# Moving one rotation step of the query projection from round 2 to round 3 of each head's four score rounds

## The chip, the cores and the metric

The kernel runs on one core of a Trainium2 chip. The metric is the device time of one execution in microseconds (us). A core has TensorE (PE; its weight loads are shown apart as PEld), VectorE (DVE), ScalarE (ACT), GpSimd (POOL) and SyncE (SP, which here only issues DMAs). Each engine works through its own list of instructions in order; they meet at semaphores only.

## The reference

Two transformer layers with adaptive layer norms on x of shape (2, 512, 512). Layer 0 is a 32-head attention with a mixture-of-experts feed-forward, layer 1 is an attention with compressed queries and keys and a LoRA feed-forward. The change lies in layer 1's attention:

```python
q_c = rmsnorm(hidden_states @ w_qa, g_qa)
q = (q_c @ w_qb).reshape(b, s, NH, QK).transpose(0, 2, 1, 3)
q_nope, q_rope = (q[..., :ND], q[..., ND:])
...
q_rope = q_rope * cos + rotate_half(q_rope) * sin
k_rope = k_rope * cos + rotate_half(k_rope) * sin
query = jnp.concatenate([q_nope, q_rope], -1)
key_s = jnp.concatenate([k_nope, k_rope], -1)
scores = jnp.einsum('bhqd,bhkd->bhqk', query, key_s) * scaling
attn = jax.nn.softmax(scores, axis=-1)
out = jnp.einsum('bhqk,bhkd->bhqd', attn, v)
...
return out @ w_o
```

with NH = 32 heads, 2 batches of 512 tokens.

## The kernel before

The key side is folded into the compressed form, so that scores are one contraction over 128 rows (64 compressed, 64 rotary). All products that need precision are done in three matmuls of split operands (high and low parts, `_hi` and `_lo`).

One batch and head is a unit u; there are 64 (`UNITS`). Two units are a couple j (32 couples). A unit has 4 rounds, one per tile of 128 queries, so there are 256 rounds s; every engine has its own loop over s, with u = s // 4. In a round:

- TensorE: `scores(s)` (L1281, three matmuls into one of two score banks; waits until round s − 2's exponential has freed the bank, and at a unit's start for `q_lo`). After it, in rounds with s % 4 == 0, `project(s // 4 + 2)` (L1268, five matmuls, L1275 to L1279, into the one bank `q_bank`): the query projection of the unit after next. Before its first matmul it waits for `qrot` ≥ 3u, that is until all three rotation steps of the unit before it have read `q_bank`. After it, in rounds 1 and 3 of a couple, `context` (L1293) multiplies probabilities with values for the couple two before, and in rounds 5 and 7 `project_out` (L1307), which waits for `cT_lo`.
- VectorE: `row_max(s)` (L1351), which waits for the scores; `row_inv(s − 1)` (L1358, a reciprocal, waits for the exponential of the round before); rotation steps; `turn(s − 3)` (L1366, transposes probabilities within blocks of 32); in round 4 of a couple `cT_lo` (L1402). After 16 couples `evict` and `stats_of` stand between.
- `rotate(u, part)` (L1335) has three parts, each of which reads `q_bank`: part 0 (L1341) and part 1 (L1343) multiply 32 of the partitions by sines and write them 32 partitions away, part 2 (L1346) multiplies all 128 by cosines. Each adds 1 to `qrot`. Part 2 also waits until the unit before has its `q_lo`.
- ScalarE: `exps(s)` (L1429), then `q_round` (L1423) in rounds with s % 4 == 0, a normalization, weight roundings, and one of the 16 DMAs of a unit per round.
- GpSimd: `normalize(s − 1)` (L1488), and in rounds with s % 4 == 3 behind it `q_sum(u + 2)` (L1479), which waits for all three rotation parts and adds them.
- SP: for each unit 12 DMAs (L1254) that collect the transposed blocks, once `turn` of its fourth round is done.

What an engine does within one round and in which order is written out by hand in these loops.

Of the kernel before, what the change touches and what calls it, by code (L numbers as in the profile page):

```python
# [16 lines left out]
TPB = S // P  # L17
# [19 lines left out]
UNITS = 2 * NH  # L37
# [37 lines left out]
def megakernel(nc, a, out):  # L75
# [3 lines left out]
    with ExitStack() as whole:  # L79
# [66 lines left out]
        def tile_stats(dve, t):  # L146

            dve.bn_stats(stats[:, t, :], x[:, t, :]).then_inc(stat_done, 1)
# [227 lines left out]
        with ExitStack() as ph:  # L376
# [95 lines left out]
            with nc.Block() as block:  # L472
                @block.sync
                def _(sp):

                    sp.dma_start(raw_f, fsrc).then_inc(ffn_in, 16)
                    sp.dma_start(raw_e[:, 0:4, :], esrc[:, 0:4, :]).then_inc(ffn_in, 16)
                    sp.dma_start(raw_e[:, 4:8, :], esrc[:, 4:8, :]).then_inc(ffn_in, 16)
# [473 lines left out]
        with ExitStack() as ph:  # L952
# [270 lines left out]
            def ge(eng, s_, v):  # L1223
                if v > 0:
                    eng.wait_ge(s_, v)
# [6 lines left out]
            def norm_ready(eng, s):  # L1232

                if s % TPB == ACT_NORM:
                    eng.wait_ge(norm_act, s // TPB + 1)
                else:
                    eng.wait_ge(norm_pool, s // TPB * (TPB - 1) + s % TPB + 1)

            def pT_ready(eng, u):
                eng.wait_ge(pT_in[u % P_SLOTS], 16 * QD * QD * (u // P_SLOTS + 1))  # L1240

            def by_block(f):

                return f.rearrange("p (t g q) -> p g t q", t=TPB, g=QD)
# [12 lines left out]
            with nc.Block() as block:  # L1257
# [75 lines left out]
                @block.vector  # L1333
                def _(dve):
                    def rotate(u, part):  # L1335

                        lo, hi = slice(KVR, KVR + 32), slice(KVR + 32, P)
                        if part == 0:
                            dve.wait_ge(q_ps, u + 1)
                            ge(dve, qsum, u)  # L1340
                            dve.tensor_tensor(qu[lo, :], q_bank[hi, :], sinq[hi, :], ALU.mult).then_inc(qrot, 1)  # L1341
                        elif part == 1:
                            dve.tensor_tensor(qu[hi, :], q_bank[lo, :], sinq[lo, :], ALU.mult).then_inc(qrot, 1)  # L1343
                        else:
                            ge(dve, qlo_done, u)
                            dve.tensor_tensor(qf[:, :], q_bank[:, :], cosq[:, :], ALU.mult).then_inc(qrot, 1)  # L1346

                    def row_max(s):
                        dve.wait_ge(s_ps, s + 1)
                        ge(dve, exp_done, s - RING + 1)  # L1350
                        dve.tensor_reduce(nmax[:, s % RING:s % RING + 1], s_bank[s % 2][:, :], AX.X, ALU.max,  # L1351
                                          negate=True).then_inc(max_done, 1)

                    def row_inv(s):
                        dve.wait_ge(exp_done, s + 1)
                        if s >= RING:
                            norm_ready(dve, s - RING)
                        dve.reciprocal(rinv[:, s % RING:s % RING + 1], rsum[:, s % RING:s % RING + 1]).then_inc(rinv_done, 1)  # L1358

                    def turn(s):  # L1360

                        u, st = s // TPB, s % TPB
                        norm_ready(dve, s)
                        if st == 0 and u >= T_SLOTS:
                            pT_ready(dve, u - T_SLOTS)
                        dve.transpose(blk[:, u % T_SLOTS, :, :, 32 * st:32 * st + 32].rearrange("p j k q -> p k j q"),  # L1366
                                      prob[s % RING]).then_inc(blk_done, 1)

                    def evict(b):
                        for n in range(TPB):  # L1370
                            dve.wait_ge(o_ps, 2 * HP * (b + 1) - 1 + n // 2)
                            dve.tensor_tensor(o_bank[n][:, :], o_bank[n][:, :], gate[:, 0, b, :], ALU.mult).then_inc(og_done, 1)
                        for n in range(TPB):
                            i = TPB * b + n
                            dve.wait_ge(og_done, i + 1)
                            dve.tensor_tensor(x[:, i, :], o_bank[n][:, :], x[:, i, :], ALU.add).then_inc(x3_done, 1)

                    def stats_of(b):
                        for t in range(TPB * b, TPB * (b + 1)):
                            dve.wait_ge(x3_done, t + 1)  # L1380
                            tile_stats(dve, t)

                    dve.wait_ge(acc_set, 1)
                    for u in (0, 1):
                        for part in range(3):
                            rotate(u, part)
                    for s in range(STEPS):
                        if s < ROUNDS:
                            row_max(s)
                        if 1 <= s <= ROUNDS:  # L1390
                            row_inv(s - 1)
                        if s % TPB == 1 and s // TPB + 2 < UNITS:
                            rotate(s // TPB + 2, 0)
                        if s % TPB == 2 and s // TPB + 2 < UNITS:
                            rotate(s // TPB + 2, 1)
                            rotate(s // TPB + 2, 2)
                        if TURN_LAG <= s < ROUNDS + TURN_LAG:
                            turn(s - TURN_LAG)
                        if s % 8 == 4 and 0 <= s // 8 - 2 < COUPLES:
                            j = s // 8 - 2  # L1400
                            dve.wait_ge(chi_done, j + 1)
                            dve.tensor_tensor(by_block(cT_lo[:, :]), ct_bank[:, :].rearrange("p (g t q) -> p g t q", g=QD, t=TPB),  # L1402
                                              by_block(cT_hi[:, :].bitcast(F32)), ALU.subtract).then_inc(clo_done, 1)
                        for b in range(B):
                            if s == 8 * (HP * (b + 1) + 2):
                                evict(b)
                                stats_of(b)
# [288 lines left out]
```

## Time and profile before

| | |
|---|---|
| three executions, us | 1023.77, 1028.85, 1021.77 |
| median, us | 1023.77 |
| profiled execution: time, us | 1023.77 |
| profiled execution: span from first to last instruction, us | 1021.9 |
| granted TensorE clock over the span, mean | 0.934 |
| busy in us: PE, DVE, ACT, POOL | 849.0, 764.2, 535.6, 520.7 |
| attention loop of layer 1, first to last row maximum (L1351), us from the start | 392.1 to 923.8 |

The timeline view lists instructions with their start, their duration, the engine, the line in the kernel, output and inputs, the number merged into the row, and in brackets the idle time of the engine before it with what ended it. Matmuls are pipelined: one starts before the one ahead has ended, and so do some VectorE instructions, so the distance from start to start counts, not the duration. The stretch view gives the busy time of each engine in a stretch. The share of busy time tells which engines have work; the order of the starts tells which wait sets the pace.

### The profile page before, as it was taken

The page shows a single profiled execution, that of the slowest core. Times are in us where ns is not written, and L with a number is a line of the kernel's source. Part 1 is how long each engine was busy: PE and PEld are TensorE (multiplying, and loading weights), DVE is VectorE, ACT ScalarE, POOL GpSimd, SP SyncE. Part 2 cuts the span into 40 slices and gives each one's busy share as a digit, 9 for nine tenths or more (in the row PEclk, how much of TensorE's full clock was granted, in tenths as well). Part 3 has the DMA queues.
Part 4 walks back from the last instruction along what each step waited for, and adds up shares of the span by engine and source line. Part 5 has one row for each costly group of instructions (what it writes and reads, how often), then busy time and mean ns, then how long its engine had stood idle before and what let it go on. Part 6 is the DMA issues. An engine that isn't in the chain of part 4 may idle for free. (4 is left out here: it accounts for less than half of the span.)

```text
span 1021.9 us, 15116 instructions
## 1 busy us (share of the span) xinstructions
PE 849.0 (83%) x4552; PEld 563.1 (55%) x4552; DVE 764.2 (75%) x1588; ACT 535.6 (52%) x1142; POOL 520.7 (51%) x449
## 2 busy tenths in 40 slices
PE   5678886599978965799999999997999999985476
PEld 1667675477767743355555555564555555643145
DVE  1759998745535525999999999999999999982453
ACT  2267874623213743665666666564666665662143
POOL 2034342012110004888888888886888888872013
PEclk9979998599987986999999999998999999998779
DMA  9430000700023770455555555553555555555101
GB/s 328 159 129 2 1 2 1 276 23 1 1 82 126 246 227 0 111 132 126 130 130 129 128 132 131 126 131 93 129 128 132 128 130 129 127 130 118 56 11 72
DMA packets 73105, 112.29 MB, mean 110 GB/s; under 512 B 18816, under 2 KB 23936, under 8 KB 72768
## 3 DMA queue, kind: packets, MB, share of 16 engines
q1 hardware_dynamic: 60736, 94.54, 33.8%
q10 hardware_dynamic: 12288, 16.79, 6.9%
q8 instruction: 36, 0.59, 0.2%
q14 instruction: 45, 0.37, 0.1%
HBM read 42.06 MB, written 2.10 MB: 43 GB/s over the span
## 5 line engine op out<-in xcount | busy, mean ns | idle before, releaser
L1351 DVE TENSOR_REDUCE nmax<-bank 128x1 f32<-128x512 f32 x256 | 171.7, 671 | 36.1 <-PE bank L1291 35.9
L1429 ACT ACTIVATE prob<-bank,nmax 128x512 f32<-128x512 f32 x172 | 118.2, 687 | 132.9 <-DVE nmax L1351 132.1
L1488 POOL TENSOR_TENSOR prob<-prob,rinv 128x512 f32<-128x512 f32 x129 | 133.5, 1042 | 42.7 <-DVE rinv L1358 42.7
L1289 PE MATMUL bank<-xk_hi,q_hi 128*128 128x512 f32 x256 | 114.2, 446 | 28.0 <-ACT prob L1429 20.8
L1366 DVE STREAM_TRANSPOSE blk<-prob 128x512 f32<-128x512 f32 x172 | 120.0, 698 | 1.7 <-ACT prob L1444 0.4
L1289 PEld LDWEIGHTS bank<-xk_hi,q_hi 128*128 128x128 f32 x256 | 48.2, 188 | 108.8 <-issue 53.0
L1483 POOL TENSOR_TENSOR q_lo<-stage_a,q_hi 128x512 fp32r<-128x512 f32 x64 | 82.6, 1291 | 47.8 <-ACT q_hi L1423 47.8
L1290 PE MATMUL bank<-xk_lo,q_hi 128*128 128x512 f32 x256 | 101.5, 396 | 0.0
L1291 PE MATMUL bank<-xk_hi,q_lo 128*128 128x512 f32 x256 | 100.9, 394 | 0.0
L1429 ACT ACTIVATE stage_a<-bank,nmax 128x512 f32<-128x512 f32 x84 | 57.7, 687 | 56.4 <-DVE nmax L1351 56.0
L1479 POOL TENSOR_TENSOR stage_a<-stage_a 128x512 f32<-128x512 f32 x64 | 82.0, 1282 | 6.3 <-DVE stage_a L1346 6.3
L204 ACT ACTIVATE n_f<-bank,mod 128x128 f32<-128x128 f32 x128 | 48.2, 463 | 50.4 <-PE bank L195 49.2
L1316 PE MATMUL bank<-b_hi,cT_hi 128*128 128x512 f32 x128 | 54.0, 422 | 22.2 <-DVE cT_lo L1402 22.2
L1488 POOL TENSOR_TENSOR stage_a<-stage_a,rinv 128x512 f32<-128x512 f32 x63 | 65.2, 1041 | 13.6 <-DVE rinv L1358 13.6
L1302 PE MATMUL bank<-raw_e,c_all 128*64 128x512 f32 x256 | 63.2, 617 | 5.5 <-DMA raw_e<-blk 5.5
L1302 PE MATMUL bank<-pT,c_all 128*64 128x512 f32 x256 | 64.2, 625 | 3.6 <-DMA pT<-blk 3.6
L1366 DVE STREAM_TRANSPOSE blk<-stage_a 128x512 f32<-128x512 f32 x84 | 58.6, 697 | 0.6
L794 POOL TENSOR_TENSOR f_g<-f_sum,gate 128x512 f32<-128x512 f32 x8 | 10.2, 1271 | 95.4 <-DVE f_sum L870 95.4
L1423 ACT ACTIVATE q_hi<-stage_a 128x512 fp32r<-128x512 f32 x64 | 40.4, 631 | 31.4 <-POOL stage_a L1479 31.4
L1341 DVE TENSOR_TENSOR stage_a<-bank,stage_a 32x512 f32<-32x512 f32 x64 | 44.5, 695 | 14.4 <-PE bank L1279 12.3
L1291 PEld LDWEIGHTS bank<-xk_hi,q_lo 128*128 128x128 f32 x256 | 48.5, 190 | 11.3
L214 DVE TENSOR_TENSOR n_h_lo<-n_f,n_h_hi 128x512 fp32r<-128x512 f32 x24 | 16.6, 692 | 46.8 <-ACT n_h_hi L210 46.8
(217 smaller groups left out, 2135.6 us busy)
## 6 DMA issues: line engine op xcount, KB each, us to landing
pT<-blk SPq DMA_DIRECT2D x384, 64.0 KB, 2.0
raw_e<-blk SPq DMA_DIRECT2D x384, 64.0 KB, 2.0
wmod<-in_wmod SPq DMA_DIRECT2D x12, 1024.0 KB, 12.0
raw_e<-in_wo SPq DMA_DIRECT2D x8, 1024.0 KB, 6.4
pT<-blk ACTq DMA_DIRECT2D x128, 64.0 KB, 2.1
raw_e<-blk ACTq DMA_DIRECT2D x128, 64.0 KB, 2.0
wqn<-in_wqn SPq DMA_DIRECT2D x8, 512.0 KB, 4.0
stage_a<-in_wqkv SPq DMA_DIRECT2D x4, 768.0 KB, 8.9
```

The source lines that it names most:

```text
L204: a_ = act.activation(self.f[:, c, :], pT[:, c * P:(c + 1) * P], ACT.Identity, bias=mod3[:, self.shift + c, b:b + 1], scale=mod3[:, self.s ...
L1289: pe.matmul(sbk, q_hi[:, u % 2, q], xk_hi[:, 2, ks], start=True, stop=False)
L1290: pe.matmul(sbk, q_hi[:, u % 2, q], xk_lo[:, 1, ks], start=False, stop=False)
L1291: pe.matmul(sbk, q_lo[:, u % 2, q], xk_hi[:, 2, ks], start=False, stop=True).then_inc(s_ps, 1)
L1302: mm = pe.matmul(ct_bank[e * KVR:(e + 1) * KVR, :], c_all[:, b * TPB + kt, :], pT[(2 * j + e) % P_SLOTS][:, :, kt * P:(kt + 1) * P], start ...
L1316: pe.matmul(o_bank[n][:, :], cT_hi[:, ts], b_hi[:, :], start=(p == 0), stop=False)
L1351: dve.tensor_reduce(nmax[:, s % RING:s % RING + 1], s_bank[s % 2][:, :], AX.X, ALU.max, negate=True).then_inc(max_done, 1)
L1366: dve.transpose(blk[:, u % T_SLOTS, :, :, 32 * st:32 * st + 32].rearrange("p j k q -> p k j q"), prob[s % RING]).then_inc(blk_done, 1)
L1429: act.activation(prob[s % RING], s_bank[s % 2][:, :], ACT.Exp, bias=nmax[:, s % RING:s % RING + 1], accum_out=rsum[:, s % RING:s % RING + ...
L1479: pool.tensor_tensor(qf[:, :], qf[:, :], qu[:, :], ALU.add).then_inc(qsum, 1)
L1483: pool.tensor_tensor(q_lo[:, u % 2, :], qf[:, :], q_hi[:, u % 2, :].bitcast(F32), ALU.subtract).then_inc(qlo_done, 1)
L1488: pool.tensor_tensor(prob[s % RING], prob[s % RING], bc(rinv[:, s % RING:s % RING + 1], [P, S]), ALU.mult).then_inc(norm_pool, 1)
```

## The change

In VectorE's loop the three rotation parts of unit s // 4 + 2 were spread as one part in the second round of a unit (s % 4 == 1) and two in the third (s % 4 == 2). Now there is one in each of the second, third and fourth rounds. Part 2 thus moves from the third round to the fourth, behind that round's row maximum and reciprocal, and the third round's transpose comes ahead of it. Nothing else differs: the prologue's rotations, the waits and the other engines' lists are the same.

```diff
@@ -1389,11 +1389,8 @@
                             row_max(s)
                         if 1 <= s <= ROUNDS:
                             row_inv(s - 1)
-                        if s % TPB == 1 and s // TPB + 2 < UNITS:
-                            rotate(s // TPB + 2, 0)
-                        if s % TPB == 2 and s // TPB + 2 < UNITS:
-                            rotate(s // TPB + 2, 1)
-                            rotate(s // TPB + 2, 2)
+                        if s % TPB and s // TPB + 2 < UNITS:
+                            rotate(s // TPB + 2, s % TPB - 1)
                         if TURN_LAG <= s < ROUNDS + TURN_LAG:
                             turn(s - TURN_LAG)
                         if s % 8 == 4 and 0 <= s // 8 - 2 < COUPLES:
```

TPB is 4.

## Rows read from the trace of the kernel before

**Rows 1.** Busy time per stretch: PE, PEld, DVE, ACT, POOL, clock, DMA share, GB/s.
```profile
500.00:550.00 50.00, 46.89 (x191) 27.88 (x188) 46.73 (x95) 30.51 (x69) 41.78 (x38) 1.00 0.56 131
```

**Rows 2.** Timeline of VectorE over one couple (start, duration, instruction, idle before).
```profile
606.24 0.69 DVE L1346 TENSOR_TENSOR stage_a<-bank,stage_a 128x512 f32<-128x512 f32 x1
...
607.47 0.65 DVE L1351 TENSOR_REDUCE nmax<-bank 128x1 f32<-128x512 f32 x1
608.05 0.14 DVE L1358 RECIPROCAL rinv<-rsum 128x1 f32<-128x1 f32 x1
608.11 0.69 DVE L1366 STREAM_TRANSPOSE blk<-stage_a 128x512 f32<-128x512 f32 x1
...
612.75 0.69 DVE L1351 TENSOR_REDUCE nmax<-bank 128x1 f32<-128x512 f32 x1 [0.30 <-PE bank L1291]
613.36 0.15 DVE L1358 RECIPROCAL rinv<-rsum 128x1 f32<-128x1 f32 x1
613.54 0.69 DVE L1343 TENSOR_TENSOR stage_a<-bank,stage_a 32x512 f32<-32x512 f32 x1
...
614.87 0.70 DVE L1366 STREAM_TRANSPOSE blk<-prob 128x512 f32<-128x512 f32 x1
615.50 0.65 DVE L1351 TENSOR_REDUCE nmax<-bank 128x1 f32<-128x512 f32 x1
...
616.75 0.65 DVE L1351 TENSOR_REDUCE nmax<-bank 128x1 f32<-128x512 f32 x1
...
621.10 0.69 DVE L1351 TENSOR_REDUCE nmax<-bank 128x1 f32<-128x512 f32 x1 [0.31 <-PE bank L1291]
...
623.84 0.65 DVE L1351 TENSOR_REDUCE nmax<-bank 128x1 f32<-128x512 f32 x1
```

**Rows 3.** Timeline of TensorE over the same couple.
```profile
607.30 0.39 PE L1275 MATMUL bank<-xk_hi,w_hi 128*128 128x512 f32 x1
...
608.99 0.50 PE L1289 MATMUL bank<-xk_hi,q_hi 128*128 128x512 f32 x1 [0.40 <-ACT prob L1429]
...
609.88 1.94 PE L1302 MATMUL bank<-raw_e,c_all 128*64 128x512 f32 x8
...
616.07 0.40 PE L1275 MATMUL bank<-xk_hi,w_hi 128*128 128x512 f32 x1
...
617.21 0.39 PE L1289 MATMUL bank<-xk_hi,q_hi 128*128 128x512 f32 x1
...
618.71 0.50 PE L1316 MATMUL bank<-b_hi,cT_hi 128*128 128x512 f32 x1 [0.65 <-DVE cT_lo L1402]
...
620.21 0.40 PE L1289 MATMUL bank<-xk_hi,q_hi 128*128 128x512 f32 x1
```

**Rows 4.** Timeline of the prologue: a projection that waits for rotation part 2.
```profile
386.27 0.69 DVE L1346 TENSOR_TENSOR stage_a<-bank,stage_a 128x512 f32<-128x512 f32 x1
...
387.02 0.80 PE L1275 MATMUL bank<-xk_hi,w_hi 128*128 128x512 f32 x1 [2.30 <-DVE stage_a L1346]
```

**Rows 5.** Timeline of VectorE near the loop's start: part 0, transpose, row maximum.
```profile
407.35 0.69 DVE L1341 TENSOR_TENSOR stage_a<-bank,stage_a 32x512 f32<-32x512 f32 x1
408.08 0.71 DVE L1366 STREAM_TRANSPOSE blk<-prob 128x512 f32<-128x512 f32 x1
408.82 0.69 DVE L1351 TENSOR_REDUCE nmax<-bank 128x1 f32<-128x512 f32 x1
```

**Rows 6.** Timeline: row maxima of rounds 15 and 239, first context matmuls between.
```profile
426.62 0.65 DVE L1351 TENSOR_REDUCE nmax<-bank 128x1 f32<-128x512 f32 x1
...
429.75 1.94 PE L1302 MATMUL bank<-pT,c_all 128*64 128x512 f32 x8 [0.64 <-DMA pT<-blk]
...
892.94 0.65 DVE L1351 TENSOR_REDUCE nmax<-bank 128x1 f32<-128x512 f32 x1
```

**Rows 7.** Timeline of GpSimd: the normalization ahead of a q_sum.
```profile
608.27 1.04 POOL L1488 TENSOR_TENSOR prob<-prob,rinv 128x512 f32<-128x512 f32 x1 [0.78 <-DVE rinv L1358]
```

**Rows 8.** Timeline of SP's queue: the DMA issues of one couple, merged.
```profile
607.58 15.89 SPq L1254 DMA_DIRECT2D pT<-blk  x24
```

## The prediction

> **What bounds the kernel now.** Four views, in this order. First the busy times by stretch: in a 50 us stretch of the attention loop VectorE is busy 46.7 us and TensorE 46.9, at a granted clock of 1.00, which is 2.4 GHz [rows 1]. With two engines both near their limit, shares don't say what a reordering is worth; the order of waits does. So second, VectorE in order of time over one couple of heads (8 rounds) [rows 2], third, TensorE over the same stretch [rows 3], and last the first and last couples [rows 6]. I write M0 to M7 for the start of the row maximum (L1351) of the rounds with s % 8 = 0 to 7. M7 is at 607.47 and the next M7 at 623.84: a couple takes 16.37 us [rows 2], and that pitch is steady all through the loop.
>
> The reader should see that the 16.37 us are one closed chain through both engines:
> - M7 at 607.47, its exponential, and then the scores of round 1 on TensorE at 608.99, which waited for ScalarE [rows 3]: 1.52.
> - scores of round 1 to the context matmuls at 609.88: 0.89; these stand ahead of the scores of round 2 in TensorE's order, and M2 starts at 612.75, after a wait for TensorE: 2.87. So M7 to M2 is 5.28 [rows 2, 3].
> - M2 to M3, VectorE alone: 2.75. M3 to M4: 1.25 [rows 2].
> - M4 to M6: 4.35, by way of cT_lo, project_out at 618.71 (waited 0.65 for it) and the scores of round 6 at 620.21; M6 waits 0.31 for them [rows 2, 3].
> - M6 to M7, VectorE alone: 2.74.
> Sum 16.37. Whatever is taken from or added to one of these links moves the whole couple.
>
> **The change, part by part.** No instruction is added or removed. Rotation part 2 (L1346, 0.69 us) moves from the round with s % 4 = 2 to the one with s % 4 = 3, so rounds 2 and 6 get shorter and rounds 3 and 7 longer. It is moved behind that round's row maximum and reciprocal and behind the previous round's transpose.
>
> *Rounds 2 and 6.* They now hold maximum, reciprocal, part 1, transpose. Maximum to reciprocal 0.61 and reciprocal to part 1 0.18 [rows 2]. Part 1 is a 32-partition operation whose input and output start elsewhere than partition 0; behind its sister part 0 the transpose starts 0.73 later and the next maximum 0.74 after that [rows 5], whereas behind part 2 the same two pitches are 0.61 (606.24 to 606.85; part 1 to transpose across part 2 is 1.33, which is 0.72 + 0.61) and 0.63 [rows 2]. With part 2 no longer between them I take the pitches of rows 5: 0.61 + 0.18 + 0.73 + 0.74 = 2.26, a saving of 0.49 and not of 0.61. If the slower pitches did not carry over, the round would be 2.13.
>
> *Rounds 3 and 7.* Maximum to reciprocal 0.61 (the maximum now starts in an emptied engine, as M2 does), reciprocal to part 2 0.06 (as reciprocal to transpose, 608.05 to 608.11; upper bound 0.18, as before part 1), part 2 to transpose 0.61, transpose to maximum 0.63: 1.91 against 1.25, so +0.66; bounds 1.87 and 2.03 [rows 2]. Rounds 2 and 3 together take 4.17 for 4.00.
>
> Which bound holds for the reciprocal-to-part-2 gap is an open choice; I take 0.06 since both start at partition 0, as the transpose does. The Trainium skill (VectorE: DVE Perf Modes, section on two Vector instructions with no wait between them) has a rule for exactly this: an instruction is held until all earlier ones have finished when its input or output starts in another quadrant of partitions than the last one used in that memory. By it part 2 behind the reciprocal is not held, and both the transpose and the maximum behind part 1 are; the rows of part 0 agree (0.73 and 0.74). It speaks against this change: the old order spared two of these holds. By it the two rounds come to 4.17; without it, to 4.00.
>
> *The wait that the move creates.* TensorE's q projection of the next head (L1275, rounds 0 and 4) waits until all three parts have read the projection's bank, and it stands in TensorE's queue ahead of the scores of rounds 1 and 5. Today part 2 ends at 606.93 (606.24 + 0.69 [rows 2]), 0.37 before TensorE gets to the projection at 607.30 [rows 3]: hidden, but only just. After the change part 2 starts at M7 + 0.61 + 0.06 = M7 + 0.67 and ends at M7 + 1.36. The projection starts 0.06 later (in the prologue part 2 ends at 386.96 and the waiting projection starts at 387.02 [rows 4]): M7 + 1.42. It takes 1.14 to the next matmul (616.07 to 617.21), plus 0.11 because the first matmul behind a wait takes 0.50 instead of 0.39 [rows 3]: the scores of round 1 start at M7 + 2.67, no longer at M7 + 1.52. Then 0.78 to the context (0.89 less the same 0.11) and 2.87 to M2: M7 to M2 is 6.32 against 5.28. So +1.04.
>
> *The projection in round 4* has the same wait, until M3 + 1.42. TensorE arrives there 3.32 behind M2 (612.75 to 616.07 [rows 2, 3]), and M3 is now M2 + 2.26, so it arrives at M3 + 1.06 and waits 0.36. The scores of round 5 are then ready at M3 + 1.42 + 1.25 + 0.89 = M3 + 3.56 (0.89 from scores to maximum, 620.21 to 621.10). VectorE asks for them only as cT_lo ends, which is 0.06 before project_out starts at 618.71, M4 + 1.90, or M3 + 3.8, and project_out itself waits for cT_lo anyway [rows 2, 3]. Hidden by 0.2; if that cover were gone it would cost up to 0.36 a couple.
>
> *Who else waits for part 2.* GpSimd's q_sum. In its queue it stands behind the normalization of the round before, which starts 0.22 after the reciprocal and takes 1.04 [rows 7]: it ends at M7 + 1.87, and part 2 at M7 + 1.36. Hidden by 0.5. The DMAs that collect a head's transposes start on the transpose of rounds 2 and 6, which comes earlier within the round; SP issues 24 of them in 15.89 us per couple [rows 8], so it has more slack with a longer couple, not less.
>
> *Sum for a couple.* 6.32 + 2.26 + 1.91 + 4.35 + 2.26 = 17.10, against 16.37: **+0.73**.
>
> **How often.** Couples before the context matmuls start (rounds 0 to 15) are bound by VectorE: there the delayed projection makes M1 and M5 late by M7 + 2.67 + 0.89 = 3.56, against 1.91 + 1.26 = 3.17 by VectorE's order, so 0.39 three times, 0.17 for two pairs of rounds and 0.04 for the first, which has no transpose in it yet, less 0.49 for round 14: +1.0 by the M7 at 426.62 [rows 2, 6]. From there to the M7 at 892.94 are 28 couples: 466.32 us, that is 26 of 16.37, a first one of 17.1 and one of 23.5 in which VectorE does the eviction (L1370) [rows 6]. The first one's context matmuls wait for a transfer until 429.75, M7 + 3.13 [rows 6]; the new chain would put them at M7 + 3.45, and everything behind is faster by 0.49 twice and slower by 0.66, so nothing comes on top. In the eviction couple VectorE alone sets the pace up to M1 and the late projection is hidden: 0.66 − 0.49 = +0.17. The 26 others and the one behind 892.94 pay 0.73 each: 19.7. Sum 1.0 + 19.7 + 0.2 = 20.9. The profiled execution took 1023.77 (span 1021.9), which is also the median of the three. 1023.8 + 20.9 = **1044.7 us**.
>
> **Rivals.**
> - *Faster: the shorter rounds 2 and 6 count and the projection is not late.* Then M7 to M2 stays 5.28 and a couple is 5.28 + 2.26 + 1.91 + 4.35 + 2.26 = 16.06, −0.31 over 28 couples, about 1015 us; SP's 15.89 of issue per couple would not yet stop it [rows 8]. For it: both of VectorE's waits in the chain are in front of M2 and M6, and the rounds behind them do get shorter. Against it: it holds only if TensorE reached the projection later than M7 + 1.42, and it is there at M7 − 0.17 today [rows 2, 3]. Chance 0.06.
> - *Mild: the late projection counts, the slower pitches don't carry over.* 6.28 + 2.13 + 1.87 + 4.35 + 2.13 = 16.76, +0.39, about 1035 us. For it: the sum of rounds 2 and 3 would then be what it is today. Against it: rows 5. Chance 0.12.
> - *Worse: part 2 is also held behind the reciprocal (0.18).* Then round 7's projection and round 3 each lose another 0.12, +0.24 over 28 couples, about 1051 us; past that point the scores of round 5 are no longer covered. Chance 0.12.
> - *No change: the projection's delay is absorbed by TensorE's idle time.* It would need slack between the scores of round 1 and M2; M2 waits for TensorE today [rows 2], so there is none. Chance 0.02.
>
> **How the numbers follow.** The forecast (1040 to 1048) has 0.68. The range runs from the mild case to the worse one: 1034 to 1052. What this kernel's measurement can tell from no change is about 1%, 10 us. The mild case lies on that edge: half of it goes to "same". Faster 0.06, same 0.08, slower 0.86.
>
> **What would show it.** In the changed profile: the couple's pitch at 17.1; L1275 waiting about 1.1 us for L1346 in rounds 0 and about 0.4 in rounds 4, 60 times in all; M7 to M2 6.3, today 5.28; rounds 2 and 6 2.26 (M2 to M3), rounds 3 and 7 1.91; the wait of M2 for TensorE grown to 0.5; the granted clock still 1.00. I would be wrong if L1275 showed no wait for L1346, if L1346 started over 0.1 behind the reciprocal, or if a new wait for a transfer stood in front of the context matmuls.

## The result and the profile after

| | before | after |
|---|---|---|
| median, us | 1026.12 (4 runs) | 1056.62 (4 runs) |
| ratio of the two | | 1.028, 95% interval 1.0244 to 1.0315 |
| profiled execution, us | 1023.77 | 1052.17 |
| its span, us | 1021.9 | 1050.4 |

The change makes the kernel slower by 2.8%. Slower was forecast, but not by this much: 1044.7 us was predicted, with 1034 to 1052 as the range. The profiled execution lies 0.2 us above the range and the median 4.6.

The page of the profile after, its busy times, the granted clock in 40 slices and the group of the projection's first matmul:

```profile
span 1050.4 us, 15116 instructions
...
PE 860.5 (82%) x4552; PEld 566.8 (54%) x4552; DVE 773.3 (74%) x1588; ACT 530.0 (50%) x1142; POOL 523.1 (50%) x449
...
PEclk9989997699969968799999999998999999998679
...
L1275 PE MATMUL bank<-xk_hi,w_hi 128*128 128x512 f32 x64 | 32.5, 508 | 53.4 <-DVE stage_a L1346 40.2
```

The busy times hardly moved; what is new is the last row. TensorE now sits idle in front of the projection for 53.4 us, 40.2 of them put down to rotation part 2; between 450 and 900 us it waits for it 51 times, where before it never did. In the order of time the same place looks like this, first VectorE over one couple (it answers to [rows 2]; M7 is the first row):

```profile
619.76 0.69 DVE L1351 TENSOR_REDUCE nmax<-bank 128x1 f32<-128x512 f32 x1
620.37 0.15 DVE L1358 RECIPROCAL rinv<-rsum 128x1 f32<-128x1 f32 x1
620.44 0.67 DVE L1346 TENSOR_TENSOR stage_a<-bank,stage_a 128x512 f32<-128x512 f32 x1
621.03 0.70 DVE L1366 STREAM_TRANSPOSE blk<-stage_a 128x512 f32<-128x512 f32 x1
...
626.14 0.69 DVE L1351 TENSOR_REDUCE nmax<-bank 128x1 f32<-128x512 f32 x1 [0.53 <-PE bank L1291]
...
626.94 0.69 DVE L1343 TENSOR_TENSOR stage_a<-bank,stage_a 32x512 f32<-32x512 f32 x1
627.66 0.71 DVE L1366 STREAM_TRANSPOSE blk<-prob 128x512 f32<-128x512 f32 x1
628.40 0.69 DVE L1351 TENSOR_REDUCE nmax<-bank 128x1 f32<-128x512 f32 x1
...
630.29 0.65 DVE L1351 TENSOR_REDUCE nmax<-bank 128x1 f32<-128x512 f32 x1
...
634.64 0.69 DVE L1351 TENSOR_REDUCE nmax<-bank 128x1 f32<-128x512 f32 x1 [0.31 <-PE bank L1291]
...
636.90 0.69 DVE L1351 TENSOR_REDUCE nmax<-bank 128x1 f32<-128x512 f32 x1
```

and TensorE over the same couple (it answers to [rows 3]):

```profile
621.26 0.47 PE L1275 MATMUL bank<-xk_hi,w_hi 128*128 128x512 f32 x1 [1.01 <-DVE stage_a L1346]
...
622.49 0.39 PE L1289 MATMUL bank<-xk_hi,q_hi 128*128 128x512 f32 x1
...
623.28 1.94 PE L1302 MATMUL bank<-raw_e,c_all 128*64 128x512 f32 x8
...
629.81 0.50 PE L1275 MATMUL bank<-xk_hi,w_hi 128*128 128x512 f32 x1 [0.24 <-DVE stage_a L1346]
...
632.25 0.50 PE L1316 MATMUL bank<-b_hi,cT_hi 128*128 128x512 f32 x1 [0.33 <-DVE cT_lo L1399]
```

Part 2 ends at 621.11, the projection starts at 621.26, the scores of round 1 at 622.49, and M2 is at 626.14: M7 to M2 is 6.38 us instead of 5.28. Rounds 2 and 6 take 2.26 (626.14 to 628.40, 634.64 to 636.90), round 3 takes 1.89, M4 to M6 4.35. The couple is 636.90 − 619.76 = 17.14 us, against 16.37.

The difference in the profiled executions, in us, laid out along the row maxima L1351 (times read from the two timelines):

| stretch | before | after | difference | forecast |
|---|---|---|---|---|
| start to first row maximum | 392.07 | 390.25 | −1.8 | 0 |
| first row maximum to that of round 15 | 34.55 | 38.80 | +4.3 | +1.0 |
| round 15 to round 23 (first couple with context) | 17.09 | 19.32 | +2.2 | 0 |
| the couple with the eviction | 23.45 | 24.48 | +1.0 | +0.2 |
| the 27 other couples | 16.375 each | 17.14 each | +20.6 | +19.7 |
| round 247 to 255 | 14.5 | 14.6 | +0.1 | 0 |
| last row maximum to the end | 98.1 | 100.2 | +2.1 | 0 |

The sum is +28.5, the difference of the spans. The steady couples are as forecast within 1 us. Rows two to four hold 7.5 us where 1.2 were forecast. The first and the last row are code that the change does not touch; why they differ is not shown. What is behind rows two and three shows in the busy times by stretch near the loop's start (columns: busy of PE, PEld, DVE, ACT, POOL; granted clock, as the mean of the stretch; DMA share; GB/s). Before:

```profile
410.00:415.00 5.00, 3.98 (x14) 2.31 (x14) 4.94 (x12) 2.21 (x7) 4.64 (x5) 1.00 0.21 50
415.00:420.00 5.00, 3.27 (x13) 1.89 (x11) 4.88 (x10) 2.69 (x7) 3.38 (x4) 1.00 0.57 134
420.00:425.00 5.00, 2.97 (x10) 1.45 (x9) 4.88 (x11) 4.12 (x10) 4.26 (x4) 1.00 0.58 136
```

After, the same stretches:

```profile
410.00:415.00 5.00, 3.83 (x11) 2.99 (x11) 3.15 (x8) 2.07 (x5) 3.73 (x4) 0.66 0.40 93
415.00:420.00 5.00, 2.81 (x9) 1.44 (x7) 4.81 (x11) 2.17 (x5) 2.08 (x2) 0.83 0.52 122
420.00:425.00 5.00, 4.60 (x11) 3.43 (x11) 2.99 (x7) 2.08 (x5) 3.56 (x3) 0.50 0.52 123
```

Before, the granted clock was 1.00 (2.4 GHz) in all of these; after, it is 0.50 (1.2 GHz) from 420 to 425, and again from 430 to 435. TensorE's order of time after shows where it falls:

```profile
409.11 0.47 PE L1289 MATMUL bank<-xk_hi,q_hi 128*128 128x512 f32 x1 [1.39 <-ACT prob L1426]
...
411.22 0.55 PE L1275 MATMUL bank<-xk_hi,w_hi 128*128 128x512 f32 x1 [1.17 <-DVE stage_a L1346]
411.56 0.63 PE L1276 MATMUL bank<-xk_lo,w_hi 128*128 128x512 f32 x1
...
413.27 0.63 PE L1289 MATMUL bank<-xk_hi,q_hi 128*128 128x512 f32 x1
```

TensorE idles 1.39 us ahead of the scores of round 7 and 1.17 ahead of the projection, and from the projection on its matmuls take 0.63 instead of 0.39 us. Projection and scores are just what VectorE waits for there, so the maximum of the round behind comes 3.2 to 3.4 us later and not 1.7 as from round 4 to 5: this happens in rounds 8, 12 and 16.

### The profile page after: what moved, and what is told of

Same layout as the page of the kernel before. It is cut to its first block and busy times, and to the rows that moved or that the text cites. A ratio compares the mean times of both kernels' runs of the same rounds, so it can differ in the third digit from the quotient of the medians.

```text
span 1050.4 us, 15116 instructions
## 1 busy us (share of the span) xinstructions
PE 860.5 (82%) x4552; PEld 566.8 (54%) x4552; DVE 773.3 (74%) x1588; ACT 530.0 (50%) x1142; POOL 523.1 (50%) x449
## 5 line engine op out<-in xcount | busy, mean ns | idle before, releaser
L1351 DVE TENSOR_REDUCE nmax<-bank 128x1 f32<-128x512 f32 x256 | 174.0, 680 | 55.2 <-PE bank L1291 53.1
L1289 PE MATMUL bank<-xk_hi,q_hi 128*128 128x512 f32 x256 | 110.8, 433 | 15.2 <-ACT prob L1426 12.2
L1289 PEld LDWEIGHTS bank<-xk_hi,q_hi 128*128 128x128 f32 x256 | 49.1, 192 | 78.7 <-issue 33.0
L1275 PE MATMUL bank<-xk_hi,w_hi 128*128 128x512 f32 x64 | 32.5, 508 | 53.4 <-DVE stage_a L1346 40.2
L1275 PEld LDWEIGHTS bank<-xk_hi,w_hi 128*128 128x128 f32 x64 | 12.4, 194 | 80.6 <-issue 42.3
L1291 PEld LDWEIGHTS bank<-xk_hi,q_lo 128*128 128x128 f32 x256 | 49.3, 193 | 11.7
## 6 DMA issues: line engine op xcount, KB each, us to landing
wmod<-in_wmod SPq DMA_DIRECT2D x12, 1024.0 KB, 11.7
```

What stands on the lines that cost most here:

```text
L1289: pe.matmul(sbk, q_hi[:, u % 2, q], xk_hi[:, 2, ks], start=True, stop=False)
L1291: pe.matmul(sbk, q_lo[:, u % 2, q], xk_hi[:, 2, ks], start=False, stop=True).then_inc(s_ps, 1)
```

## The experiments

**Which reader matters: parts 1 and 2 swapped.**

```diff
-                            rotate(s // TPB + 2, s % TPB - 1)
+                            rotate(s // TPB + 2, (0, 2, 1)[s % TPB - 1])
```

> The changed kernel with parts 1 and 2 swapped: part 0 in round 1, part 2 in round 2, part 1 in round 3 of a head. The last reader of the projection's bank still stands in round 3, so by the theory (the projection waits for the last reader, whichever part it is) L1275 keeps its wait, now for L1343, and the chain from the row maximum of round 7 to that of round 2 stays about 6.4 us. But part 2 now stands between the two slow pitches: round 2 should take 1.91 and round 3 2.22 us, together no more than in the changed kernel, and round 6 1.91 instead of 2.26. Pitch of a couple 6.42 + 1.91 + 2.22 + 4.35 + 1.91 = 16.8 us against 17.14. Rival, that it matters that the 128-partition part 2 is the one moved: then the wait goes away and the pitch is about 16.1 or less.

Measured: 1044.19 us in one run. VectorE's timeline over a couple:

```profile
618.42 0.66 DVE L1351 TENSOR_REDUCE nmax<-bank 128x1 f32<-128x512 f32 x1
...
620.63 0.69 DVE L1351 TENSOR_REDUCE nmax<-bank 128x1 f32<-128x512 f32 x1
...
624.90 0.69 DVE L1351 TENSOR_REDUCE nmax<-bank 128x1 f32<-128x512 f32 x1 [0.53 <-PE bank L1291]
...
626.79 0.65 DVE L1351 TENSOR_REDUCE nmax<-bank 128x1 f32<-128x512 f32 x1
...
629.00 0.69 DVE L1351 TENSOR_REDUCE nmax<-bank 128x1 f32<-128x512 f32 x1
```

The pitch is 16.86 us (M7 at 618.42, the next at 635.28; 16.8 was expected), and M7 to M2 is 6.48 (6.42 expected). Round 2 takes 1.89 and round 3 2.21, and TensorE now waits in front of the projection for L1343 (27 times between 450 and 900 us, 20.1 us in all). So the wait does not hang on which part was moved but on the round of the last reader. And 0.28 us a couple of the change's loss depend on how the three parts are dealt over the rounds, and not on the wait, which is still there.

**The wait alone, in the kernel before.**

```diff
                         if s % TPB == 0 and s // TPB + 2 < UNITS:
+                            ge(pe, blk_done, s - 3)
                             project(s // TPB + 2)
```

> The kernel before with VectorE's list untouched and a wait added alone: the projection of rounds 0 and 4 waits until the transpose of the round before (M7 + 1.33) is done, which is about when part 2 ends in the changed kernel. Theory, that the late projection is the cost: maximum of round 7 to that of round 2 grows from 5.28 to 6.29 us, pitch 16.37 + 1.01 = 17.4 us, more than the changed kernel's 17.14, since the shorter rounds 2 and 6 are missing. Rival, that VectorE's longer rounds 3 and 7 are the cost: pitch stays 16.4.

Measured: 1067.58 us in one run. Lines are one further down here; the largest waits of TensorE from 450 to 900 us:

```profile
PE bank L1275 <- DVE blk L1367: 55.5, 49, 1.6
```

and VectorE over a couple:

```profile
612.64 0.65 DVE L1352 TENSOR_REDUCE nmax<-bank 128x1 f32<-128x512 f32 x1
...
613.89 0.65 DVE L1352 TENSOR_REDUCE nmax<-bank 128x1 f32<-128x512 f32 x1
...
616.17 0.69 DVE L1352 TENSOR_REDUCE nmax<-bank 128x1 f32<-128x512 f32 x1 [0.95 <-PE bank L1291]
...
618.94 0.69 DVE L1352 TENSOR_REDUCE nmax<-bank 128x1 f32<-128x512 f32 x1 [0.54 <-PE bank L1291]
```

M7 to M2 is 618.94 − 612.64 = 6.30, as expected to 0.01. The pitch is 17.59 instead of the expected 17.4: M4 to M6 also grew, from 4.35 to 4.54. There the projection's delay in round 4 is not covered, because M3 to M4 is still 1.25; in the changed kernel the longer round 3 is what covers it. So the wait alone costs 1.2 us a couple, and the moved work gives 0.45 of it back. The rival, that VectorE's longer rounds 3 and 7 are the cost, is out: they are not in this kernel, and its pitch did not stay at 16.4.

Near the loop's start the clock falls here too: it is 0.66 from 415 to 420, the first row maximum to that of round 15 takes 40.95 us and the couple behind it 19.10. So the late projection alone brings the loss of rows two and three with it, with VectorE's list as before.

**The wait taken away by position.** The projection behind the scores of rounds 1 and 5:

```diff
-                        if s % TPB == 0 and s // TPB + 2 < UNITS:
+                        if s % TPB == 1 and s // TPB + 2 < UNITS:
                             project(s // TPB + 2)
```

> The changed kernel with the projection issued one round later on TensorE, behind the scores of rounds 1 and 5. Its wait for part 2 should vanish, as it then starts at M7 + 2.3. Theory, that what counts is TensorE's work between the scores of round 1 and those of round 2: the projection's 1.14 us now lies in the chain itself, maximum of round 7 to that of round 2 6.4, pitch 17.2 us, as slow as the changed kernel (17.14) without any wait for part 2. Rival, that the wait as such is what costs: pitch 16.1 us.

Measured: 1047.62 us in one run. Between 450 and 900 us no wait of L1275 for part 2 is left, and yet:

```profile
619.24 0.65 DVE L1351 TENSOR_REDUCE nmax<-bank 128x1 f32<-128x512 f32 x1
...
622.57 0.69 DVE L1351 TENSOR_REDUCE nmax<-bank 128x1 f32<-128x512 f32 x1 [1.14 <-PE bank L1291]
```

M1 to M2 has grown to 3.33 and the pitch is 17.23. Taking the wait away by position gives nothing back, since the projection's 1.14 us then lie between the scores of rounds 1 and 2 instead of ahead of both. In the kernel before, it ran while TensorE would have waited for round 7's exponential anyway; that cover is what the change gives up, as part 2 now ends only when the exponential does (621.11 and 621.18 in the changed kernel).

The clock in this run tells something else:

```profile
415.00:420.00 5.00, 2.96 (x7) 1.55 (x7) 4.88 (x12) 1.59 (x5) 3.78 (x5) 0.70 0.54 128
```

It falls although no projection waits, and this costs nothing that shows: the first row maximum to that of round 15 takes 34.25 us, less than before the change, and the next couple 17.22. With the projection behind the scores, M0 to M1 stays 1.25 to 1.35 us in rounds 4 to 16. In the changed kernel it does, because VectorE waits there for the projection and the scores behind it.

**The clock near the loop's start.** The changed kernel with filler matmuls whose result nobody reads:

```diff
+                        if 1 <= s <= 16:
+                            for _ in range(4 if s % TPB == 0 else 2):
+                                pe.matmul(ct_bank[:, :], xk_hi[:, 2, 0:P], xk_hi[:, 2, 0:S], start=True, stop=True)
                         if s % TPB == 0 and s // TPB + 2 < UNITS:
                             project(s // TPB + 2)
```

> The changed kernel with idle TensorE time filled in rounds 1 to 16: two matmuls (0.46 us) behind the scores of each round, four (0.92 us) ahead of the waiting projection, into a bank that nobody reads yet. Theory for the part of the loss that the forecast lacked (the granted clock of 0.50 to 0.84 in the changed kernel's rounds 7 to 17): the clock falls because TensorE is idle too much while it waits. Then the clock stays 1.00 there, the first row maximum to that of round 15 takes about 35.5 us instead of 38.8, and the couple from round 15 to round 23 17.1 to 17.5 instead of 19.3: about 5 us less in all. Rival, the clock falls for another reason: no gain, or a loss by the added matmuls.

Measured: 1049.61 us (median of 4), ratio to before 1.0235 (1.0195 to 1.0274). The stretches:

```profile
410.00:415.00 5.00, 4.07 (x16) 2.47 (x14) 4.81 (x10) 3.15 (x7) 4.54 (x5) 1.00 0.00 0
415.00:420.00 5.00, 4.75 (x20) 3.60 (x20) 4.51 (x10) 3.01 (x8) 4.18 (x4) 1.00 0.61 142
420.00:425.00 5.00, 3.92 (x16) 2.64 (x15) 4.91 (x11) 2.04 (x5) 3.32 (x4) 1.00 0.52 122
```

The clock stays at 2.4 GHz, the first row maximum to that of round 15 takes 35.7 us instead of 38.8, the next couple 17.14 instead of 19.32, and the pitch after that is 17.13, unchanged. M0 to M1 is 1.66 to 1.72 us in rounds 4 to 16. The loop is 6.2 us shorter. It takes 22.0 us more than before (553.7 against 531.7); the forecast was 20.9.

**The same filler in the kernel before** (two matmuls a round):

> Control: the same two filler matmuls in rounds 1 to 16 of the kernel before, whose clock was 1.00 there without them. Clock theory: nothing changes, first maximum to that of round 15 34.5 us, the next couple 17.1. If filler matmuls helped in some other way, it would get faster here too.

Measured: 1026.94 us in one run; first row maximum to round 15 35.0, pitch 16.38. The next couple took 16.43 and not the expected 17.1, but the one behind it took 17.07: the two together 33.5 us, as before. The loop is 532.3 us against 531.7. The filler gains nothing where the clock was not lost.

**The changed kernel again.**

> The changed kernel unaltered, for a second trace. Theory, that the drop of the granted clock in rounds 7 to 17 and its 5 to 6 us belong to the change: again about 38.8 us from the first row maximum to that of round 15, 19.3 for the next couple, steady pitch 17.14. Rival, that they were chance of one execution: 35.5 and 17.1.

Measured: 1052.88 us (median of 4), ratio 1.0253 (1.0209 to 1.0298). Its trace has 38.8 and 19.4 us in the two stretches and a pitch of 17.14; the loop takes 559.9 us in both traces. The stretch from 415 to 420:

```profile
415.00:420.00 5.00, 4.28 (x11) 3.02 (x12) 3.15 (x8) 2.13 (x6) 3.55 (x4) 0.66 0.51 121
```

The fallen clock belongs to the change, not to one execution.

**The opposite move: parts earlier.**

```diff
-                        if s % TPB and s // TPB + 2 < UNITS:
-                            rotate(s // TPB + 2, s % TPB - 1)
+                        if s % TPB == 1 and s // TPB + 2 < UNITS:
+                            rotate(s // TPB + 2, 0)
+                            rotate(s // TPB + 2, 1)
+                        if s % TPB == 2 and s // TPB + 2 < UNITS:
+                            rotate(s // TPB + 2, 2)
```

> The opposite move: parts 0 and 1 in round 1, part 2 in round 2 of a head. Theory (the rounds behind the row maxima of rounds 2 and 6 are on the chain, those behind 1 and 5 have a wait of 0.3 to 0.5 us in them to give): round 2 takes 1.91 instead of 2.75 us, round 1 2.98 instead of 2.76, round 5 2.98 instead of 2.52; VectorE alone would give a couple of about 15.4 to 15.6 us. SP's 24 DMA issues took 15.89 us in the kernel before, so I expect SP to become the bound at about 16.0 to 16.1 us, some 10 us faster than before (ratio 0.990). Rival, VectorE and TensorE bound: 15.5 us, ratio 0.975. Rival, only the number of slow pitches counts: no change.

Measured: 1018.42 us (median of 10), ratio 0.9941 (0.9908 to 0.9974), a little short of the 0.990 expected. Most couples alternate between 15.5 to 15.9 and 16.2 to 16.9 us, mean 16.0. SP's queue and one of the waits from 450 to 900 us:

```profile
541.85 16.66 SPq L1254 DMA_DIRECT2D pT<-blk  x24
558.61 15.56 SPq L1254 DMA_DIRECT2D raw_e<-blk  x24
574.27 16.32 SPq L1254 DMA_DIRECT2D pT<-blk  x24
```
```profile
PE bank L1302 <- DMA pT<-blk: 10.8, 12, 1.8
```

SP issues without a pause, and the context matmuls wait for transfers. VectorE's and TensorE's chain is down to 15.5 us, and the bound has moved to SP. The whole is held back by 1.0 us more in the eviction couple and by 4.4 us more outside the loop, both against the profiled execution before. The clock falls near 429 us (0.74 from 430 to 435).

**With filler on top.**

> Parts 0 and 1 in round 1, part 2 in round 2 (as in the run with the early parts), and two filler matmuls (0.46 us, into a bank nobody reads yet) behind the scores of each of the rounds 1 to 16. In the run with the early parts the granted clock still fell near 429 us and the couple of rounds 15 to 23 took 17.07 us. If that is the clock, it comes to about 15.9, a gain of 1.2 us and no more; the steady pitch stays 15.5 to 16.8 (mean 16.0). Rival, the first couple is slow for its transfers: it stays near 17.

Measured: 1019.95 us (median of 10), ratio 0.9956 (0.9936 to 0.9976). The couple from round 15 to 23 came to 15.97 as expected, but the first row maximum to that of round 15 grew from 34.6 to 37.5 us:

```profile
420.00:425.00 5.00, 3.39 (x10) 2.45 (x9) 4.72 (x11) 2.33 (x6) 3.49 (x4) 0.72 0.56 131
```

The clock fell near 422 us, where it had stayed at 1.00 without filler, so filler matmuls are no dependable cure. The expected net gain of 1.2 us did not come.

**SP relieved.** One of 12 issues per head goes to GpSimd's queue (with a semaphore of its own, for which readers also wait), on top of the last kernel:

```diff
+                                if (g, jj) != (QD - 2, QD - 1):
-                                move(sp, u, g, jj).then_inc(pT_in[u % P_SLOTS], 16)
+                                    move(sp, u, g, jj).then_inc(pT_in[u % P_SLOTS], 16)
...
+                        if st == 3 and 1 <= u <= UNITS:
+                            move_ready(pool, u - 1)
+                            move(pool, u - 1, QD - 2, QD - 1).then_inc(pT_pl[(u - 1) % P_SLOTS], 16)
```

> As the run with the early parts and filler, but one of SP's 12 DMA issues per head goes to GpSimd's queue. Theory, that SP's queue bounds the version with the early parts (its 24 issues take 15.6 to 16.7 us per couple without a pause): SP's demand falls by a twelfth, the waits of the context matmuls for transfers go, and every couple takes about 15.5 us, as the undisturbed ones do; mean pitch 15.5 instead of 16.0. Rival, the transfers themselves or their landing are the limit: pitch stays 16.0. GpSimd is busy some 13.5 us of a couple, so if its issue costs over 1 us each it could bind instead.

Measured: 998.64 us in one run, pitch 15.5 to 15.6 in every couple behind the first but the one with the eviction. SP's queue:

```profile
537.01 14.36 SPq L1256 DMA_DIRECT2D pT<-blk  x22
552.26 15.71 SPq L1256 DMA_DIRECT2D raw_e<-blk  x22
```

It is now idle between 551.4 and 552.3, no context matmul waits for a transfer between 450 and 900 us, and VectorE is busy 49.1 of the 50 us from 500 on. Of the 21.6 us against the run before, the steady couples give 11.7 and the one of rounds 247 to 255 gives 2.9 (14.5 for 17.4); 5 us lie outside the loop, which the relief does not explain. The repeated run below is the one to go by for the total.

**Without filler, timed.**

> Parts 0 and 1 in round 1, part 2 in round 2, and one of SP's 12 DMA issues per head given to GpSimd's queue; no filler matmuls. As in the run with filler the steady pitch should be 15.53 us, and the whole about 997 to 1002 us, ratio about 0.975. Rival, that the filler matmuls were part of that gain: about 1010 us.

Measured: 1005.23 us (median of 4), ratio 0.9777 (0.9728 to 0.9826), pitch 15.53. This is faster than both kernels. In the profiled execution (1009.84) the clock was lost near the start (0.77 from 405 to 430): first row maximum to round 15 took 40.0 us, against 36.2 with filler, where the clock was 1.00 there. So the gain is real but smaller than expected: 997 to 1002 was reached by the fastest of the four (999.87) only.

**The same relief in the kernel before.**

> Control: the kernel before with the same one DMA issue per head moved from SP to GpSimd, VectorE's order untouched. Theory, that the kernel before is bound by the chain through VectorE and TensorE and not by SP's queue: the pitch stays 16.37 us. Rival, that SP's queue was a bound there too: pitch 16.0 or less.

Measured: 1021.65 us in one run, pitch 16.38. SP's queue was no bound there; with the same relief the early order has 15.53.

## Why the prediction was right or wrong

**The chain.** Right. M7 to M2, M2 to M3, M3 to M4, M4 to M6, M6 to M7 add up to 16.37 before, and the same links add up to 17.14 after; 17.10 was forecast. The wait-alone run shows that a delay of the projection enters M7 to M2 in full.

**Rounds 2 and 6 at 2.26.** Right: 2.26. Both slow pitches carried over (627.66 to 628.40 is 0.74).

**Rounds 3 and 7 at 1.91.** 1.89. Part 2 starts 0.07 behind the reciprocal, so the choice of 0.06 over 0.18 was right. By the Trainium skill's rule on start quadrants (VectorE: DVE Perf Modes, two Vector instructions with no wait between them) it is not held there, and the transpose and maximum behind part 1 are. The trace agrees in all three (0.07, 0.72 and 0.74), and with parts 1 and 2 swapped as well, where round 2 falls to 1.89. The prediction says that the old order spared two such holds; it spared one net, as part 2 was itself late behind part 1 there (0.72). The sum of 4.17 has that right.

**The created wait.** Right in place and size: 1.01 in round 0 (about 1.1 forecast), 0.24 in round 4 (0.36), M7 to M2 6.38 (6.32). From the end of part 2 to the start of the projection it took 0.15 instead of 0.06, and 0.06 of that arrived at M2. Behind it, the swapped and the shifted projection show that the price hangs on the round of the last reader and on the projection's 1.14 us, not on the wait as such.

**"The granted clock still 1.00."** This is the step that failed. In the sum it stands as three terms, all priced at 2.4 GHz: +1.0 for rounds 0 to 15, nothing for the first couple with context and +0.2 for the eviction couple. They took +4.3, +2.2 and +1.0, which is 7.5 us for 1.2. The rows I had showed the clock at 1.00 in the steady loop [rows 1], and I carried that over to the loop's start, where TensorE has least to do and the new wait is added to idle time that is there already. The filler run measures the first two terms: with the clock held they are 35.7 and 17.14 us, which is +1.1 and +0.05 against before, as forecast.

For the eviction couple the cause stays argued. In the kernel before the clock is lost there as well (0.59 from 699.4 to 704.4 us); what differs is how soon it is back. The stretch from 15 to 20 us behind the row maximum of round 143, in the kernel before:

```profile
704.40:709.40 5.00, 4.79 (x21) 3.42 (x20) 4.58 (x11) 3.78 (x9) 3.88 (x4) 1.00 0.49 113
```

in the changed kernel:

```profile
720.50:725.50 5.00, 4.79 (x18) 2.43 (x15) 3.90 (x9) 2.67 (x6) 2.39 (x3) 0.84 0.45 105
```

and in the filler run, whose code from round 17 on is that of the changed kernel:

```profile
719.10:724.10 5.00, 4.80 (x21) 2.87 (x18) 4.60 (x11) 2.90 (x7) 3.04 (x3) 0.98 0.46 108
```

The couple took 23.45, 24.48 and 23.74 us. Where the clock was back sooner it cost +0.3, near the +0.2 of the forecast; no run holds the clock there and changes nothing else.

With 6.3 us more the forecast would have been 1051, against 1052.17 for the profiled execution. The steady couples account for 0.9 of what is left. The median lies 4.5 us higher still, and 2.35 of that are in the median before as well. The second trace of the changed kernel (1055.89 us) has the same loop and starts it 3.7 us later, so in that one the excess lies ahead of the loop.

**The baseline.** The profiled execution before was 1023.77; the later median is 1026.12. On the medians the change costs 30.5 us, on the profiled executions 28.4, of which 28.2 lie in the loop.

**The rivals.** The faster one is out: it needed a projection that is not late. Its shorter rounds are nevertheless real, which the early move turned into a gain. The mild one is out (rounds 2 and 6 took 2.26, not 2.13), and so is the worse one (part 2 started 0.07 behind the reciprocal, not 0.18): the time it gave, 1051, is near the result, but by another mechanism.

## What to carry to other kernels

Before an operation that reads a shared buffer is moved later, look for who waits for its last reader and what that engine could do meanwhile; here 0.37 us of slack was all there was, and 0.77 us a couple were lost for it. Write the loop down as a closed chain of links: the same five numbers that gave the loss also said which rounds have time to give, and the opposite move with SP relieved gained 2.2%. And price a new wait of TensorE separately where it has little work: there it may cost the clock as well.

## What was not expected of the hardware

TensorE's clock fell from 2.4 to 1.2 GHz near the loop's start without one long pause: from 399 us until it fell near 411, the longest idles ahead of a matmul were 1.39 and 1.17 us, with short bursts of matmuls between them. The Trainium skill (TensorE: Matmul & The Clock Gate, section on a second failure mode) tells of bf16 matmuls that cycle through PSUM banks and whose frequent short idles between groups cost the clock; the rows here, of other matmuls, agree in kind.

The late projection is not needed for it: the clock also fell with the projection moved behind the scores (0.70) and in the kernel with early parts. Nor do the idles alone sort the runs. Between the clock's rise and 430 us the longest idle was 0.7 to 1.0 us in the kernel before, its two variants and the changed kernel with filler, and all four kept the clock. The kernel with early parts kept it past an idle of 2.11 us, until near 429; with filler its longest idle was 1.65 us and the clock fell near 422; with filler and SP relieved idles of up to 1.66 us cost nothing. What decides it is open.

SP's DMA issues set a floor of their own: in the kernel with early parts 24 issues took 15.5 to 16.7 us per couple. One issue of 12 moved to GpSimd, which spent 0.54 us on it, was worth 0.4 us per couple there (15.96 to 15.53) and nothing in the kernel before.
